# First rounds of the last attention made inside the layer ahead, its low parts and norms on other engines

## The edit

A new function `narrow_front` holds a6's first rounds: the splitting of its weights, the first batch's context, `k` and `q` rounds with the placing, and the norm and `hT` of batches 0 and 1. f5 calls them between its groups, whose loops are written out for that, with two PSUM banks more. a6 then begins at step 0 instead of -14; its `v` round of batch 0 and the `q` and `k` rounds of batch 1 stand in steps 0, 1 and 3. For later batches ScalarE reads a `k` or `q` bank twice, once as the rounded high part and once exact, and GpSimd subtracts one from the other for the low part, which VectorE did out of PSUM. The norms of the linear layer, but the last, are applied by ScalarE (scale and bias), with GpSimd making the bias. Buffers move into areas of weights; the linear layer's work tiles get memory of their own.

```diff
+    if ready:
+        FIRST = 0
...
+    if ready:
+        done = [("hT", 0), ("q", 0), ("k", 0), ("hT", 1)]
+        sooner = {("v", 0): (0, 1), ("q", 1): (1, 0), ("k", 1): (3, 0)}
+        EVENTS = [(*sooner.get((kind, n), (s, o)), kind, n) for s, o, kind, n in EVENTS if (kind, n) not in done]
+    def context_step(f):
+        return FIRST if f == 0 else 1 if ready and f == 1 else 8 * f + CTX
...
                     was, m = BEFORE[kind, n]
-                    pe.wait_ge(sem[consumed[was]], m + 1)
+                    if linear and was in ("k", "q"):
+                        pe.wait_ge(sem[was + "_kept"], m)
+                    else:
+                        pe.wait_ge(sem[consumed[was]], m + 1)
...
                     hT_low(n)
                 elif kind in "qk":
-                    low_part(kind, n)
+                    if not linear:
+                        low_part(kind, n)
...
                     last = nc.scalar.activation(hi[:, c, :], ps[:, c * S:(c + 1) * S], ACT.Identity, bias=bias[:, c:c + 1])
                 last.then_inc(sem[kind + "_hi"], 1)
+                if linear:
+                    act.wait_ge(sem[kind + "_lo"], f)
+                    for c in range(NCH):
+                        last = nc.scalar.activation(exact[kind][:, c, :], ps[:, c * S:(c + 1) * S], ACT.Identity, bias=bias[:, c:c + 1])
+                    last.then_inc(sem[kind + "_kept"], 1)
+            def linear_apply(n):
+                act.wait_ge(sem["l_neg"], n + 1)
+                after(act, sem["v"], n + 1)
+                for j in range(TB):
+                    last = nc.scalar.activation(l_hn[:, j, :], chip.x[:, n * TB + j, :], ACT.Identity, bias=l_neg[:, j:j + 1], scale=lb.rstd[:, j:j + 1])
+                last.then_inc(sem["l_hn"], 1)
...
+                for i in ITEMS:
+                    if 0 < i < B and T == item_step(i) + 2:
+                        linear_apply(i - 1)
...
                 pool.wait_ge(sem["l_rstd"], n + 1)
-                after(pool, sem["v"], n + 1)
+                after(pool, sem["l_hn"], n)
                 for j in range(TB):
-                    last = nc.gpsimd.tensor_scalar(l_hn[:, j, :], chip.x[:, n * TB + j, :], lb.mv[:, j, 0:1], lb.rstd[:, j:j + 1], ALU.subtract, ALU.mult)
-                last.then_inc(sem["l_hn"], 1)
+                    last = nc.gpsimd.tensor_scalar(l_neg[:, j:j + 1], lb.mv[:, j, 0:1], lb.rstd[:, j:j + 1], -1.0, ALU.mult, ALU.mult)
+                last.then_inc(sem["l_neg"], 1)
+            def low_part(kind, f):
+                lo, hi = (k_lo, k_hi) if kind == "k" else (q_lo, q_hi)
+                pool.wait_ge(sem[kind + "_kept"], f)
+                for c in range(NCH):
+                    pool.wait_ge(*placed(kind, UPB * (f - 1) + c))
+                    last = nc.gpsimd.tensor_tensor(lo[:, c, :], exact[kind][:, c, :], hi[:, c, :].bitcast(F32), ALU.subtract)
+                last.then_inc(sem[kind + "_lo"], 1)
             def linear_bias(n):
...
+def narrow_front(nc, chip, stage, w, even, even_parts, odd_parts):
...
+    p.qa, p.ka = (odd_parts[:, i * 4096:(i + 1) * 4096].rearrange("p (r g s) -> p r g s", r=RING, g=PPU) for i in range(2))
...
+    def project(pe, kind, ps):
+        if kind == "q":
+            pe.wait_ge(sem["k_lo"], 1)
+            pe.wait_ge(sem["hT_lo"], 1)
+        else:
+            pe.wait_ge(sem["ctx_lo"], 1)
+        pe.wait_ge(sem["W_lo"], "kqv".index(kind) + 1)
+        _, hi, lo = weights[kind]
+        h_hi, h_lo = (p.hT_hi, p.hT_lo) if kind == "q" else (p.ctx_hi, p.ctx_lo)
+        for o in range(2):
+            passes = [(W, h, kc) for W, h in ((hi, h_hi), (hi, h_lo), (lo, h_hi)) for kc in range(KC)]
+            for i, (W, h, kc) in enumerate(passes):
+                last = nc.tensor.matmul(ps[:, o * S:(o + 1) * S], W[:, kc, o * P:(o + 1) * P], h[:, kc, :], start=(i == 0), stop=(i == len(passes) - 1))
+        last.then_inc(sem[kind + "p"], 1)
...
             prefetch(sp, sem["wload"])
+            p.context(sp, 0)
+            sp.wait_ge(sem["dequant"], 2)
+            p.ones(sp)
+            p.context(sp, 1)
+            p.place(sp, "k", 0)
+            p.place(sp, "k", 1)
+            p.place(sp, "q", 0)
+            p.place(sp, "q", 1)
...
-            with pe.Fori(1, GROUPS - 1) as g:
-                q.transpose_h(pe, g + 1)
-                down(g)
-                up(g + 1)
-            down(GROUPS - 1)
+            q.transpose_h(pe, 2)
+            p.project(pe, "k", ps_p[0])
+            p.transpose_h(pe, 0, ps_p[1])
+            down(1)
+            p.project(pe, "q", ps_p[0])
+            up(2)
+            q.transpose_h(pe, 3)
+            p.transpose_h(pe, 1, ps_p[1])
+            down(2)
+            up(3)
...
+                if g == 1:
+                    steps = {0: lambda: batch_stats(0), 4: lambda: p.apply(dve, 0), 5: lambda: batch_stats(1)}
+                elif g == 2:
+                    steps = {1: lambda: p.low_part(dve, "q", ps_p[0])}
                 for f in range(NF):
                     low_y(g, f)
                     if f in steps:
                         steps[f]()
                 if g + 1 < GROUPS:
...
+                if g == 0:
+                    dve.wait_ge(sem["wload"], LOADS)
+                    for kind in "kqv":
+                        p.weights_low(dve, kind)
+                if g == 1:
+                    p.low_part(dve, "k", ps_p[0])
+                    p.hT_low(dve, 0, ps_p[1])
+                    p.apply(dve, 1)
+                if g == 2:
+                    p.hT_low(dve, 1, ps_p[1])
                 if g + 2 < GROUPS:
                     norm_stats(nc, dve, chip.x, sa, na, (g + 2) * GT, GT, g + 2)
...
-            with act.Fori(0, GROUPS - 1) as g:
-                q.keep_hT(act, g + 1)
-                keep_y(g + 1)
+            q.keep_hT(act, 1)
+            act.wait_ge(sem["wload"], LOADS)
+            for kind in "kqv":
+                p.weights_high(act, kind)
+            p.context_high(act)
+            keep_y(1)
+            q.keep_hT(act, 2)
+            p.high_part(act, "k", ps_p[0])
+            p.hT_high(act, 0, ps_p[1])
+            p.high_part(act, "q", ps_p[0])
+            keep_y(2)
+            q.keep_hT(act, 3)
+            p.hT_high(act, 1, ps_p[1])
+            keep_y(3)
...
+            nc.gpsimd.memset(p.row_of_ones.bitcast(F32), 1.0).then_inc(p.sem["row_of_ones"], 1)
             residual(0)
-            with pool.Fori(1, GROUPS) as g:
+            for g in range(1, GROUPS):
                 norm_rstd(nc, pool, chip, sa, na, GT, g)
                 norm_rstd(nc, pool, chip, sem, q.nb, GT, g)
                 residual(g)
+                if g == 1:
+                    p.context_low(pool)
+                if g == 2:
+                    p.rstd(pool, 0)
+                    p.rstd(pool, 1)
...
+                  lambda: quantised_ffn(nc, chip, "f5", w5, fetch6, front5(), front6()),
+                  lambda: narrow_head_attention(nc, chip, "a6", w6, fetch7, linear=w7, out=out, ready=front6())]
...
```

More of the change, by code:

```diff
@@ L674, in _, with narrow_head_attention @@
                 early_rstd(nc, pool, chip, e_sem, g)
-def narrow_head_attention(nc, chip, stage, w, prefetch, late=(), x_rest=(), linear=None, out=None, start=()):
+def narrow_head_attention(nc, chip, stage, w, prefetch, late=(), x_rest=(), linear=None, out=None, start=(), ready=None):
     H, HD = 16, 16
@@ L775, in narrow_head_attention @@
             lb = norm_buffers(nc, ctx, stage + "_l", TB)
+            l_neg = sb("l_neg", [P, TB])
+            exact = {kind: sb(f"{kind}_exact", [P, NCH, S]) for kind in "kq"}
             amax, qscale, iscale = (sb(n, [P, NBLK]) for n in ("amax", "qscale", "iscale"))
-            l_hn, v, grid, low, t_, up, rows_, WT, xT = (linear.work[:, n, :, :] for n in range(9))
+            l_hn, v, grid, low, t_, up, rows_, WT, xT = (sb(f"work{n}", [P, TB, D]) for n in range(9))
         ps_s = [pb(f"s{i}", [P, TB, S]) for i in range(2)]
@@ L781, in narrow_head_attention @@
         ps_proj = [pb(f"proj{i}", [P, BANK]) for i in range(NPROJ)]
[L782 to L788, removed]
+        names = ("stats aggr veps rstd hn ones bq W_hi W_lo ctx ctx_hi ctx_lo xbias wload late x_next x_rest "
+                 "row_of_ones ka_ones x_first ident k_raw q_raw v_raw consts hTp qp kp vp mTp OTp BTp outp hT_hi hT_lo q_hi q_lo k_hi k_lo vb m_hi m_lo rinv on oT xadd "
+                 "score nmax st exp pv osb qrow0 qrow1 qrow2 qrow3 krow0 krow1 krow2 krow3 mrow0 mrow1"
+                 + (" e_stats e_aggr e_veps e_rstd e_hn" if start else "")
+                 + (" l_stats l_aggr l_veps l_rstd l_hn amax qscale iscale v grid unit low big t_ up upp step rows_ "
+                    "XTp linp kept l_xbias l_xadd stored l_neg k_kept q_kept" if linear else ""))
+        made = ready.sem if ready else {}
+        sem = {**stage_semaphores(nc, chip, stage, " ".join(name for name in names.split() if name not in made)), **made}
```

(167 more changed lines are left out.)

24 lines of the change are left out of this document (14 added, 10 removed).

## The program it belongs to

```python
x = x + _L2_ffn_ref(_layernorm(x, axis=-1), ...)     # layer norm, silu(h @ w1 + b1) @ w2 + b2, residual + 0.5 * z
x = x + _L3_xattn_ref(_layernorm(x, axis=-1), ctx_1024, ctx_1024, ...)
# q = h @ wq.T + bq; k, v = ctx @ w.T + b; 16 heads of 16
# softmax(q k / sqrt(16)) v, then out @ wo.T + bo
x = x + _L3_ffn_ref(_layernorm(x, axis=-1), ...)
# x and weight in blocks of 32: scale = max|block| / 7.5, nearest value of a 6-bit grid; out = xd @ wd.T + bias
```

## Baseline

| | |
|---|---|
| median of 3 runs | 1656.29 us (1650.82 to 1656.81) |
| the profiled execution's own time | 1660.04 us |
| its span in the trace | 1658.2 us |
| mean granted TensorE clock | 0.915 |
| busy: PE, PEld, DVE | 1421.3 us (86%), 1144.0 us (69%), 1082.6 us (65%) |
| busy: ACT, POOL | 841.9 us (51%), 478.8 us (29%) |

### Profiler output for the unedited kernel

The page is one execution under the profiler, slowest core; times in us unless marked ns, Lnnn a source line. Parts: engine busy times, 40 slices in busy tenths (PEclk is TensorE's granted clock), DMA queues, the critical chain, the costliest instruction groups (busy, mean ns, idle before and its releaser), DMA issues. The chain is left out here.

```text
span 1658.2 us, 29352 instructions
## 1 busy us (share of the span) xinstructions
PE 1421.3 (86%) x9650; PEld 1144.0 (69%) x9650; DVE 1082.6 (65%) x2481; ACT 841.9 (51%) x1960; POOL 478.8 (29%) x426
## 2 busy tenths in 40 slices
PE   4899883999999769999999985799777995888885
PEld 3666553888888668888888863699655884655553
DVE  4677645666665648777778777544387735687776
ACT  2466552444444447666667664255345442554551
POOL 2112002667777610000000000455323302144343
PEclk7899886999999979999999997799988996798997
DMA  5322134555566355554555433122262003221210
GB/s 146 123 88 83 53 103 165 132 161 139 130 153 151 59 149 134 134 120 114 121 127 119 107 112 135 45 77 78 87 218 83 1 0 82 73 76 61 66 47 26
DMA packets 140109, 168.91 MB, mean 102 GB/s; under 512 B 20136, under 2 KB 131880, under 8 KB 137448
## 3 DMA queue, kind: packets, MB, share of 16 engines
q1 hardware_dynamic: 114712, 131.16, 27.4%
q0 software_dynamic: 16032, 27.01, 7.6%
q10 hardware_dynamic: 9264, 9.44, 1.9%
HBM read 75.66 MB, written 24.12 MB: 60 GB/s over the span
## 5 line engine op out<-in xcount | busy, mean ns | idle before, releaser
L1226 ACT ACTIVATE a_probT<-a_t 128x512 f32<-128x512 f32 x256 | 151.8, 601 | 172.4 <-PE a_t L946 144.8
L1027 DVE TENSOR_REDUCE a_nmax<-a_s 128x2 f32<-128x512 f32 x256 | 171.0, 685 | 101.4 <-PE a_s L942 101.2
L942 PE MATMUL a_s<-a_ka,a_qa 48*128 48x256 f32 x512 | 124.9, 346 | 46.8 <-DVE a_nmax L1027 21.7
L63 POOL TENSOR_TENSOR a_rstd<-a_veps,minus_half 128x2 f32<-128x2 f32 x32 | 23.2, 724 | 480.3 <-DVE a_veps L57 480.2
L942 PEld LDWEIGHTS a_s<-a_ka,a_qa 48*128 48x128 f32 x512 | 79.8, 205 | 107.5 <-issue 59.7
L597 ACT ACTIVATE a_prob<-a_score,a_nmax 128x256 f32<-128x256 f32 x256 | 120.0, 479 | 34.4 <-DVE a_nmax L490 34.2
L490 DVE TENSOR_REDUCE a_nmax<-a_score 128x2 f32<-128x512 f32 x128 | 87.9, 687 | 75.7 <-PE a_score L383 75.7
L1762 POOL DMA_INDIRECT x_rows<-early_hn,scatter_row x60 | 129.5, 2159 | 16.4 <-issue 16.4
L946 PE MATMUL a_t<-a_qa,a_ka 50*128 50x256 f32 x512 | 124.9, 342 | 2.5 <-DMA a_qa<-a_m_lo 1.3
L1706 ACT ACTIVATE f_gate<-f_gate 128x512 f32<-128x512 f32 x64 | 38.3, 599 | 131.9 <-PE f_gate L1511 113.6
L1621 DVE TENSOR_TENSOR f_y<-f_gate,f_value 128x512 f32<-128x512 f32 x64 | 44.1, 688 | 81.8 <-PE f_value L1511 81.8
(11 more groups left out here) (382 smaller groups left out, 4418.4 us busy)
## 6 DMA issues: line engine op xcount, KB each, us to landing
area_odd<-in_L_experts SPq DMA_DIRECT2D x15, 1536.0 KB, 6.8
a_k_hi<-a_k_fresh_hi SPq DMA_DIRECT2D x128, 128.0 KB, 2.4
a_ctxT<-in_ctxT SPq DMA_DIRECT2D x64, 128.0 KB, 2.7
a_ka<-a_k_hi SPq DMA_DIRECT2D x128, 64.0 KB, 2.6
a_k_lo<-a_k_fresh_lo SPq DMA_DIRECT2D x64, 128.0 KB, 2.4
a_q<-a_q_fresh_lo SPq DMA_DIRECT2D x64, 128.0 KB, 2.4
a_q<-a_q_fresh_hi SPq DMA_DIRECT2D x62, 128.0 KB, 2.4
a_qa<-a_q_hi SPq DMA_DIRECT2D x120, 64.0 KB, 2.6
```

What stands on the lines that cost most here:

```text
L942: last_s = nc.tensor.matmul(ps_s[i][:, half, :], qa[rows, u % RING, j, half * P:(half + 1) * P], ka[rows, u % RING, j, :], start=True, sto ...
L1027: nc.vector.tensor_reduce(nmax[:, u % 2, :, i * PPU + j], ps_s[i][:, :, :], AX.X, ALU.max, negate=True).then_inc(sem["nmax"], 1)
L1226: nc.scalar.activation(probT[:, t % NPT, i, :, :], ps_t[i][:, :, :], ACT.Exp).then_inc(sem["exp"], 1)
```

## A guess before measuring

VectorE's score maxima were taken to set the steady part's pace, and TensorE to be full in the feed-forward layer. Terms 19 + 6 + 4 + 1 - 5 = 25 us gave about 1631 us, range 1615 to 1643.

## Timing with the edit

Change in run time: -0.87%.

The changed kernel takes 1644.24 us (median of 6 runs, 1642.71 to 1647.26); the kernel before takes 1656.9 us in the six runs that count for the comparison. The ratio is 0.9913, 95% interval 0.9885 to 0.994: about 0.9% faster, half of the gain that was forecast.

The account below looks back on a forecast made before the run.

Parts of the forecast that it names:

- Dead time between the layers: From the feed-forward layer's last addition to the last attention's first score maximum: making the preamble earlier removes some 19 us.
- The first eight steps: Ramp of the last attention: with TensorE's clock still high and nearly the same work, another 6 us gained.
- The price in the feed-forward layer: Feed-forward layer ahead, TensorE always busy: 24 projection matmuls and 16 transposes lengthen it, taken as 5 us.
- The steady part: Attention's steady part: VectorE's score maxima set the pace; of 13 us taken from VectorE, 4 us credited as gain.
- The end: Last batch's chain: 1 us gained from GpSimd's normalising.
- The strongest way to end slower: Attention: ScalarE's added work delays exponentials, over 4 us a batch through seven batches, ending near 1660 us; slower given 0.02.

## Looking back

### Why the prediction had the side right and the size wrong

The kernel became faster mainly because the last attention's first rounds are made inside the feed-forward layer. With that alone, and the other two moves undone, the ratio to the kernel before was 0.9859 (0.9813 to 0.9905). In its trace the last two layers, from the feed-forward layer's first low part of y, took 375.14 us, against 388.40 before and 373.83 with the whole change.

The forecast of 1631 us stood for a gain of 25 us, and 12.7 were measured between medians (1656.9 to 1644.24 us), which is 1.2 us above the range's upper end. The measured ratio, 0.9913, applied to the 1656.29 us that the forecast started from gives 1641.9 us, just inside it. Term by term:

- Dead time between the layers, forecast at 19 us: right. From the last addition to the first score maximum it fell from 21.82 to 1.67 us, by 20.15 us.
- The first eight steps, forecast at 6 us by the higher clock of TensorE: mis-sized, they measured 2.4 us (24.32 to 21.91). The clock did rise, from 0.57 to 0.84, but it was not the limit. ScalarE waited 2.42 us for the third batch's context, whose load stood behind other DMAs in SyncE's order, with the first exponentials behind it and TensorE waiting 4.00 us for them. With that load put first the eight steps took 19.76 us, at a clock of 0.77.
- The price in the feed-forward layer, forecast at 5 us of TensorE's work: mis-sized, it measured 8.7 us. The work itself came out near 5 us, but from a wrong count: there are 8 transposes and not 16, and with 24 projection matmuls they take 4.5 us. What was left out is VectorE. It stood in line for the norm of a later group, and the splitting of three weights ahead of it made it late, until TensorE waited. With that splitting moved into VectorE's idle time the layer cost 4.4 us over before instead of 8.7.
- The steady part, forecast at 4 us because VectorE sets the pace and loses work: near in size, 5.2 us (190.25 to 185.01), but the step behind it failed, so the size is luck. The gain did go with the low parts: four kernels that had them on GpSimd took 184.25 to 186.36 us in that stretch, three that had them on VectorE 189.63 to 196.35 us. But TensorE's clock was 0.94 to 0.96 in the four and 0.87 to 0.91 in the three, and in the batch that ran at the full clock in all of them the four were slower, 25.97 to 26.13 against 25.22 to 25.24 us. VectorE's relief was eaten up: it waited 1.04 us in such a batch for an operation behind ScalarE's added reading, and other operations of its own grew, one from 444 to 914 ns. Why the clock was higher stays open.
- The end, forecast to gain 1 us by a quicker norm: wrong, and this is the term that failed in sign; it lost 4.5 us (51.96 to 56.47). The norm is quicker on ScalarE, 594 instead of 1224 ns a tile. But in ScalarE's order the norm of the last batch but one stands ahead of the copy of the last batch's head outputs, and ScalarE waited 2.58 us for GpSimd's part of it. VectorE's additions of the last two batches' attention, 11.50 us apart in the kernel before, were 15.74 us apart. With only the norms put back on GpSimd they were 11.51 us apart, and the end took 50.21 us.

So the steady part, with the moves between engines, came out 5.2 us shorter and the end 4.5 us longer, and the early start brought the rest. Whether the change is better without those moves is not settled: the ratio to the kernel before is 0.9859 without both, 0.9895 without the norms', 0.9911 without the low parts' and 0.9913 with all, with intervals that overlap.

The strongest way to end slower was that ScalarE's added work would delay exponentials and cost over 4 us a batch. No such loss came. ScalarE's added work did cost waits, but small ones: VectorE waited for it 6.3 us in all over six batches of the steady part, and at the end TensorE waited once, where nothing ran beside it.

### What to carry to other kernels

Work moved into a busy layer costs more than the busy engine's own time: follow each added instruction to what stands behind it on its own engine, and put it where that engine waits anyway. Before an operation goes to another engine, look at what it will wait for there and what stands behind it in that engine's order; in the steady part such a wait can be free (185.01 us with the norms on ScalarE, 185.31 without), and in the last batch it is paid in full. Work taken off the busiest engine is no gain by itself: with the low parts off VectorE a batch at full clock took 25.97 us, and 25.23 with them on it. When a stretch gets shorter, compare parts of it that ran at the same clock before crediting the move. A ramp that runs at a low clock need not be bound by the clock: look at what the first long wait in it is for.

### What the runs showed of the hardware that was not expected

The time of one execution up to the first low part of y, nearly the same code in all seven kernels profiled, ran from 1265.69 to 1272.56 us. That is half as much as the whole gain, so that parts of this size are only seen when the trace is cut at moments behind it.

TensorE's clock nearly doubled the price of a wait: in the end of the changed kernel 2.67 us of waiting (0.58 with the norms put back), in a stretch with TensorE busy for 2.87 of 6 us, were followed by a granted clock of 0.51, near 1.2 GHz, and a projection of 3.75 us that takes 1.97 us at 2.4 GHz.

The low parts on GpSimd did not come free for VectorE: with them there, two of VectorE's operations in the steady part took 914 and 784 ns in the mean, against 444 and 527 ns in the kernel before, and 442 and 528 ns in the kernel with only the low parts put back.
